# Extra dense matmuls ahead of and among the short one-hot matmuls of a graph kernel's adjacency stage

## The chip, the cores and the metric

One core of one Trainium2 chip. The metric is the device time of one execution in microseconds; the kernel before takes 3345.05 us (median of 3 runs, 3342.34 to 3345.23).

## The reference

Four graph layers with residual connections over 3125 nodes with 128 features and 100,000 edges, which come sorted by target node. Each begins with a layer norm and a ReLU:

```python
x = x + rgcn(h, W[3], root[3], b)        # 3 convolutions, 5 edge types, mean over a node's edges of a type
x = x + h @ W_self.T + b + (sum over edges, both ways, of h[src]) @ W_neig.T + b
x = x + sage(relu(sage(h)))              # 2 convolutions, mean over a node's edges
x = x + gyro(h)                          # a scan over each node's edges with Mobius additions
```

A segment sum over the edges is the core of all of them.

## The kernel before, in words

The kernel turns the segment sums into dense matrix products. It first builds, in DRAM, a count matrix `adj`: for each target node, each of 5 edge types and each of 25 tiles of 128 source nodes, how many edges there are. Six convolution layers then stream `adj` (or its sum over the types, `sum_adj`) back and multiply it with the features (L1176, 128x512 fp16 matmuls). A last stage gathers rows for the scan.

The stages follow one another as separate blocks, with all engines meeting in between: the prologue, the adjacency stage (`build_adjacency`), the six layers, the scan. A block's engines wait for each other only by semaphores.

**The adjacency stage.** For each target node the kernel has a list of up to 64 edges, each with the source's place in its tile (`low_t`) and its tile and type (`code_t`, 125 values). The one-hot matrices of both, 64 edges by 128 and 64 edges by 125, multiplied by each other on TensorE, give that node's counts. The lists of two target tiles lie in partitions 0 to 63 and 64 to 127, so two nodes' matmuls (`j` is 0 and 1) go to the two halves of the array's rows. A node thus costs one matmul of 64 rows, 128 columns of weights and 125 moving columns (L753).

A step `k` handles 32 nodes of both tiles. Its 64 matmuls are issued as four groups `v` of 16 (8 nodes by 2 halves), and each group fills four PSUM banks, two for each half; two groups fill all eight. There are 48 full steps (`SB` is 13: four steps for `s` of 0 to 11) and two with only one half, so 192 groups of 16 and 8 groups of 8 matmuls, 3136 in all.

Who does what, and in which order:
- TensorE (`count`, L741) waits at each step until the step's one-hot matrices are there (semaphore `hot`, L742), and at each group until ScalarE and VectorE have emptied the banks that the group two earlier filled (`by_act`, `by_dve`). The last matmul of a group signals `used`.
- ScalarE empties 13 of the 16 bank pairs of two steps (L664, 128x1000 fp32 to fp16), VectorE the other 3 (L662), one in an even step and two in an odd one.
- VectorE also makes the one-hot matrices for the next step in one of two buffers (L689): first `hot_low`, for which it waits until TensorE has used up the step before the present one; then it empties a bank pair of the present step's group 0; then `hot_code`; then, in odd steps, a bank pair of group 2.
- GpSimd counts the edges of each type (L671, L674) beside the first part of the stage.
- SyncE stores a half of `batch` after each two steps (L772, two transfers of 2,000 KB); the half may be filled again after they have landed.

```python
for k in range(4):
    count(0, k, 2, True)                      # s = 0
with pe.Fori(1, SB - 1) as s:                 # s = 1 .. 11
    for k in range(4):
        count(s, k, 2)
for k in range(2):
    count(SB - 1, k, 1)                       # one half only
```

Of the kernel before, what the change touches and what calls it, by code (L numbers as in the profile page):

```python
# [21 lines left out]
D = 128  # L22
# [17 lines left out]
RW = D + 4  # L40
TW = RW + D
STEPS = 4


TALL = 2
# [102 lines left out]
def build(nc, A, upto=99):  # L148
    ctx = ExitStack()
    FINISHED.clear()  # L150
    with ctx:
# [55 lines left out]
        with ExitStack() as for_adjacency:  # L207
            def sb_for_adjacency(name, shape, dtype):
                return for_adjacency.enter_context(nc.sbuf_tensor(name, shape, dtype))

            low_t = sb_for_adjacency("low_t", [P, SB, P], HF)
            code_t = sb_for_adjacency("code_t", [P, SB, P], HF)
            rel_v = sb_for_adjacency("rel_v", [P, 2 * SB, KB], HF)
            count_to = sb_for_adjacency("count_to", [P, P, OH], HF)
            prologue(nc, A, locals())
            if upto >= 1:
                build_adjacency(nc, locals())
# [396 lines left out]

def build_adjacency(nc, m):

    banks, adj = m["banks"], m["adj"]
    count_to, low_t, code_t, rel_v, cnt, rcnt = (m[k] for k in ("count_to", "low_t", "code_t", "rel_v", "cnt", "rcnt"))
    with stage(nc, "b_") as (sb, sem):

# [24 lines left out]
        def evacuated(s, k, v):  # L645

            if isinstance(s, int) and s == SB - 1:
                on_dve = sum(w <= v for w in LAST_DVE) + k * len(LAST_DVE)
                return s * PER_ACT + (k * EIGHTS + v + 1 - on_dve), s * PER_DVE + on_dve
            return s * PER_ACT + upto_eighth(False, k, v), s * PER_DVE + upto_eighth(True, k, v)  # L650

        def area(v, j):
            at = (v % 2 * 2 + j) * 1024
            return banks[:, at:at + 1024]
# [11 lines left out]
        with programs(nc) as block:  # L666
            @block.gpsimd
            def _(pool):
                c = Tally(pool, counting)
                for r in range(R):  # L670
                    c.chain(pool.tensor_scalar(of_rel[:, :, :], rel_v[:, 0:T, :], float(r + 1), None, ALU.is_equal))  # L671
                    n = KB // 2
                    while n > 1:
                        c.chain(pool.tensor_tensor(of_rel[:, :, 0:n], of_rel[:, :, 0:n], of_rel[:, :, n:2 * n], ALU.add))  # L674
                        n //= 2
                    c.chain(pool.tensor_tensor(cnt[:, :, r], of_rel[:, :, 0], of_rel[:, :, 1], ALU.add))
                assert c.at == COUNTED, c.at
# [61 lines left out]
            @block.tensor  # L739
            def _(pe):  # L740
                def count(s, k, halves, first=False):  # L741
                    pe.wait_ge(hot, s * 8 + (k * 2 + 2))  # L742
                    for v in range(EIGHTS):
                        if not (first and k == 0 and v < 2):
                            at = (s, k, v - 2) if v >= 2 else (s, k - 1, v + 2) if k else (s - 1, 3, v + 2)
                            by_act_at, by_dve_at = evacuated(*at)
                            pe.wait_ge(by_act, by_act_at)
                            pe.wait_ge(by_dve, by_dve_at)
                        for n in range(8):
                            i = v * 8 + n  # L750
                            for j in range(halves):
                                rows = slice(j * KB, j * KB + KB)
                                last = pe.matmul(area(v, j)[:, n * P:n * P + C], hot_low[rows, k % 2, :, i],  # L753
                                                 hot_code[rows, k % 2, :, i], start=True, stop=True)
                        last.then_inc(used, 1)

                for k in range(4):
                    count(0, k, 2, True)
                with pe.Fori(1, SB - 1) as s:
# [3 lines that stand above are left out]
                    count(SB - 1, k, 1)  # L763
# [640 lines left out]
def scan_trips(dve, m, most, most_all, most_one, more_f, ends_f, ends, more_i, twice, total_i, trips_vec, maxed, counted):  # L1404
# [9 lines left out]
    v(dve.tensor_reduce(most_one[:, :], most_all[:, :], AX.X, ALU.max))  # L1414
    v(dve.tensor_scalar(ends_f[:, :], most_all[:, :], float(KB), float(STEPS - 1), ALU.min, ALU.add))
    v.settle()
# [3 lines left out]
    v(dve.tensor_copy(more_i[:, :], more_f[:, :]))  # L1420
    v(dve.tensor_scalar(ends[:, :], ends[:, :], STEPS.bit_length() - 1, None, ALU.logical_shift_right))
    v.settle()

    v(dve.tensor_scalar(trips[:, 0:1], ends[:, 0:1], float(KB // STEPS // 2), None, ALU.min))
    v(dve.tensor_scalar(trips[:, 2 * n + 1:2 * n + 2], more_i[:, :], KB.bit_length() - 1, None, ALU.logical_shift_right))
# [29 lines left out]
def gyro_sum(nc, A, m):  # L1455
# [4 lines left out]
    NP = len(STOPS) + 1  # L1460
    BLOCK = KB // STEPS
    PAIR = 2
# [3 lines left out]
    with stage(nc, "g_") as (sb, sem):  # L1466
        own = sb("own", [P, T, RW], FP)
        own_x = m["base"]
        source, source_a = sb("source", [P, STEPS, T], I32), sb("source_a", [P, 2 * STEPS, TALL], I32)
        ring, ring_a = sb("ring", [P, STEPS, T, RW], FP), sb("ring_a", [P, 2 * STEPS, TALL, RW], FP)  # L1470
        junk = sb("junk", [P, PAIR, T, D], HF)
# [465 lines left out]
```

## Time and profile before

| | |
|---|---|
| median of 3 runs | 3345.05 us |
| the profiled execution's own time | 3347.6 us |
| its span in the profile | 3346.0 us |
| adjacency stage: first one-hot matrix begun | 110.20 us |
| first and last short matmul of it | 117.78 to 521.68 us |
| first matmul of the next stage | 538.40 us |
| TensorE busy over the span | 1832.6 us (55%) |
| VectorE busy | 2012.4 us (60%) |
| ScalarE busy | 740.6 us (22%) |

Times are in microseconds from the span's start. PE is TensorE's matmuls, PEld its weight loads, DVE is VectorE, ACT ScalarE, POOL GpSimd. In a timeline row the first number is the start and the second the length; "x32" is a merged run of 32 instructions. The granted clock is a share of 2.4 GHz: 0.50 is 1.2 GHz, 1.00 is 2.4 GHz, and a value between is a stretch with some of each. Matmuls overlap in the pipeline, so the busy time of many is not their count by the mean of one.

### The profile page before, as it was taken

The numbers are of one execution on the slowest core, as the hardware profiler recorded it, in microseconds if no ns is written. First come the engines' busy times: TensorE is split into PE (matmuls) and PEld (weight loads), VectorE is DVE, ScalarE is ACT, GpSimd is POOL, SyncE is SP. The second block draws the span as 40 slices with busy tenths as digits, with TensorE's granted clock in tenths as the row PEclk, the third lists the DMA queues.
The fourth block names the chain that finished last, engine by engine and source line by source line (L and its number), as shares of the span: only waits on it lengthen the run. The fifth ranks groups of instructions, "written<-read, shape, count | busy, mean of one in ns | idle before, by whom it ended". The sixth has DMA issues, their size and how long they took to land. (4 is left out here: it accounts for less than half of the span.)

```text
span 3346.0 us, 42982 instructions
## 1 busy us (share of the span) xinstructions
PE 1832.6 (55%) x12048; PEld 1011.5 (30%) x12048; DVE 2012.4 (60%) x9226; ACT 740.6 (22%) x1618; POOL 1109.9 (33%) x1136
## 2 busy tenths in 40 slices
PE   1699997999889998999968788000000000000000
PEld 1456554555535554555544344000000000000000
DVE  7787774576534442111135323278888888888886
ACT  1477771000000000001001101022222222222322
POOL 6720000000000002300000004677777777777751
PEclk8555557999989999999979799555555555555555
DMA  3255668999698885988678257322222222222210
GB/s 105 100 245 250 264 264 309 334 332 316 226 319 275 274 274 169 338 273 276 222 232 258 96 184 256 87 55 54 55 55 54 55 55 54 55 55 54 52 39 15
DMA packets 332359, 584.28 MB, mean 175 GB/s; under 512 B 29680, under 2 KB 303406, under 8 KB 325782
## 3 DMA queue, kind: packets, MB, share of 16 engines
q1 hardware_dynamic: 289094, 489.50, 42.2%
q0 software_dynamic: 39168, 90.90, 10.5%
q10 hardware_dynamic: 3920, 2.03, 0.2%
q14 instruction: 129, 1.06, 0.1%
q8 instruction: 48, 0.79, 0.1%
HBM read 454.84 MB, written 127.54 MB: 174 GB/s over the span
## 5 line engine op out<-in xcount | busy, mean ns | idle before, releaser
L1176 PE MATMUL bank<-l_slot,parts 128*128 128x512 f16 (+1 forms) x6300 | 1244.7, 357 | 61.9 <-DMA l_slot<-adj 43.3
L1559 POOL DMA_INDIRECT g_ring<-table,g_source x764 | 726.2, 950 | 261.4 <-issue 235.3
L1176 PEld LDWEIGHTS bank<-l_slot,parts 128*128 128x128 f16 x6300 | 556.6, 99 | 679.8 <-DMA l_slot<-adj 44.6
L753 PE MATMUL bank<-b_hot_code_b,b_hot_low_b 64*128 64x125 f16 x3136 | 380.3, 403 | 40.5 <-ACT b_batch L664 18.0
L1300 DVE SCALAR_TENSOR_TENSOR l_acc<-bank,rcnt,l_acc 128x128 f32<-128x128 f32 x300 | 85.4, 345 | 494.4 <-PE bank L1187 494.2
L1216 ACT ACTIVATE l_sums<-bank,unscales 128x512 f32<-128x512 f32 (+1 forms) x126 | 79.9, 634 | 1313.9 <-PE bank L1176 1313.9
L664 ACT ACTIVATE b_batch<-bank 128x1000 f16<-128x1000 f32 x316 | 295.7, 1002 | 123.8 <-PE bank L753 123.6
L1621 ACT ACTIVATE parts<-g_ring,g_c 128x128 f32<-128x128 f32 x764 | 227.4, 386 | 410.9 <-DVE g_c L1779 410.9
L753 PEld LDWEIGHTS bank<-b_hot_code_b,b_hot_low_b 64*128 64x128 f16 x3136 | 238.6, 148 | 182.0 <-ACT b_batch L664 69.6
L1795 DVE SCALAR_TENSOR_TENSOR bank<-bank,g_ab,parts 128x128 f32<-128x128 f32 x876 | 242.7, 352 | 54.8 <-ACT parts L1621 51.1
L1397 POOL DMA_DIRECT2D sum_adj<-l_total x14 | 11.9, 853 | 721.6 <-DVE l_total L1290 721.6
L1698 DVE CUSTOM_DVE_ANT_0 g_junk_h<-g_ring,g_own 128x128 f16<-128x128 f32 x764 | 212.2, 284 | 48.5 <-DMA g_ring<-table,g_source 48.5
L1375 POOL MEMSET table_sb<- 128x100 f32 x1 | 0.2, 182 | 606.8 <-POOLq L83 606.8
L1706 DVE CUSTOM_DVE_ANT_0 g_junk<-bank,g_ring 128x128 f16<-128x128 f32 x764 | 175.5, 283 | 3.7 <-DVE bank L1795 3.7
L689 DVE TENSOR_TENSOR b_hot_low_b<-count_to,low_t 128x4096 f16<-128x4096 f16 x50 | 122.6, 2452 | 87.1 <-PE bank L753 78.2
L1290 DVE TENSOR_TENSOR l_total<-l_total,l_slot 128x6656 f16<-128x6656 f16 (+3 forms) x56 | 169.6, 3069 | 3.4 <-DMA l_slot<-adj 3.4
L1621 ACT ACTIVATE parts<-g_ring_a,g_c 128x128 f32<-128x128 f32 x112 | 38.8, 394 | 470.1 <-DVE g_c L1779 470.1
L1356 POOL CAST place_i<-place 128x25 int32<-128x25 f32 x1 | 0.2, 205 | 392.1 <-POOLq L83 392.1
L1559 POOL DMA_INDIRECT g_ring_a<-table,g_source_a x112 | 106.4, 950 | 49.5 <-issue 49.5
L689 DVE TENSOR_TENSOR b_hot_code_b<-count_to,code_t 128x4000 f16<-128x4000 f16 x50 | 120.3, 2407 | 0.0
L1270 DVE TENSOR_SCALAR_CACHE_REDUCE l_above<-l_key_all,key 128x3200 f16<-128x3200 f32 x30 | 106.2, 3538 | 10.5 <-DMA l_key_all<-key_row 10.5
L1257 DVE TENSOR_TENSOR l_slot<-l_slot,bank 128x512 f16<-128x512 f16 (+3 forms) x175 | 59.5, 384 | 81.4 <-PE bank L1152 58.9
(279 smaller groups left out, 2036.2 us busy)
## 6 DMA issues: line engine op xcount, KB each, us to landing
l_slot<-adj SPq DMA_DIRECT2D x90, 1664.0 KB, 7.5
l_slot<-adj SPq DMA_DIRECT2D x90, 1536.0 KB, 6.9
adj<-b_batch SPq DMA_DIRECT2D x49, 2000.0 KB, 6.2
l_slot<-sum_adj SPq DMA_DIRECT2D x18, 1664.0 KB, 8.6
l_slot<-sum_adj SPq DMA_DIRECT2D x18, 1536.0 KB, 8.6
g_ring<-table,g_source POOLq DMA_INDIRECT x764, 2.6
sum_adj<-l_total POOLq DMA_DIRECT2D x6, 1664.0 KB, 8.5
l_column<-sum_adj SPq DMA_DIRECT2D x6, 1664.0 KB, 11.8
```

What stands on the lines that cost most here:

```text
L664: eng.activation(to, of, ACT.Copy).then_inc(by_act, 1)
L689: dve.tensor_tensor(to[:, k % 2], count_to[:, 0:n, :], codes[:, bass.ds(s, 1), at:at + OH].broadcast_to([P, n, OH]), ALU.is_equal).then_in ...
L753: last = pe.matmul(area(v, j)[:, n * P:n * P + C], hot_low[rows, k % 2, :, i], hot_code[rows, k % 2, :, i], start=True, stop=True)
L1176: one = pe.matmul(bank, now[:, a, part, :], slot[hb % slots][:, 0:n, (a - a0) * NB:(a - a0 + 1) * NB], start=(k == 0 and a == 0 and part = ...
L1270: dve.tensor_scalar(above[:, :], key_all[:, :], m["key"][:, bass.ds(seq, 1)], None, ALU.is_gt, ALU.add, accum_out=m["place"][:, bass.ds(se ...
L1290: dve.tensor_tensor(to, to, of, ALU.add).then_inc(summed, 1)
L1300: dve.scalar_tensor_tensor(acc[:, t, :], psum[3 + BANK[b]][:, t * D:t * D + D], scale[:, tiles_of(g, k), r][:, t:t + 1] if len(scale.shape ...
L1559: pool.indirect_dma_start(l.ring[:, k, t, :], None, table, bass.IndirectOffsetOnAxis(l.source[:, k, t:t + 1], 0)) \
L1621: one = act.activation(add[:, t, :], l.ring[:, k, t, 0:D], ACT.Copy, scale=gamma[:, t:t + 1])
L1698: one = dve.tensor_tensor_reduce(out=junk_h[:, slot % PAIR, t, :], in0=l.ring[:, slot, t, 0:D], in1=own[:, t, 0:D], scale=1.0, scalar=0.0, ...
L1706: one = dve.tensor_tensor_reduce(out=junk[:, k % PAIR, t, :], in0=u[:, t, :], in1=l.ring[:, k, t, 0:D], scale=1.0, scalar=0.0, op0=ALU.mul ...
L1795: one = dve.scalar_tensor_tensor(u[:, t, :], u[:, t, :], ab[:, 0, t:t + 1], add[:, t, :], ALU.mult, ALU.add)
```

## The change

Only TensorE's program in the adjacency stage changes. It now issues 40 matmuls of an identity matrix (128x128 fp16, made in the prologue) with 512 columns of `parts[0]` (fp16, made in the prologue too) before the first step, with nothing that they wait for. In each group, behind the waits for empty banks and ahead of the group's short matmuls, it issues one such matmul for each half, that is two in a full group and one in the last eight groups. All write into the banks that the short matmuls overwrite afterwards, and nobody reads what they leave. No wait is added or removed: 432 matmuls are added (40, 2 x 192, and 8).

```diff
+RUN_UP = 40
...
-    banks, adj = m["banks"], m["adj"]
+    banks, adj, ident_h = m["banks"], m["adj"], m["ident_h"]
+    dense = m["parts"][0][:, 0:2, :, :].rearrange("p t h d -> p (t h d)")
...
                             pe.wait_ge(by_act, by_act_at)
                             pe.wait_ge(by_dve, by_dve_at)
+                        for j in range(halves):
+                            pe.matmul(area(v, j)[:, 0:4 * D], ident_h[:, :], dense, start=True, stop=True)
                         for n in range(8):
                             i = v * 8 + n
...
                         last.then_inc(used, 1)
 
+                for i in range(RUN_UP):
+                    pe.matmul(area(0, i % 2)[:, 0:4 * D], ident_h[:, :], dense, start=True, stop=True)
                 for k in range(4):
                     count(0, k, 2, True)
```

## Rows read from the trace of the kernel before

**Rows 1.** the page: busy tenths of TensorE and its granted clock, 40 slices of 84 us.
```profile
PE   1699997999889998999968788000000000000000
...
PEclk8555557999989999999979799555555555555555
```

**Rows 2.** busy time by engine and granted clock in a stretch of the stage.
```profile
core 0: us, PE busy (x) PEld busy (x) DVE busy (x) ACT busy (x) POOL busy (x), PEclk, DMA share, GB/s
...
200.00:250.00 50.00, 47.52 (x402) 29.76 (x400) 38.64 (x23) 38.06 (x41) 0.00 (x0) 0.50 0.58 246
```

**Rows 3.** groups by line, 200 to 500 us: count | busy us, mean ns | idle before.
```profile
L753 PE MATMUL bank<-b_hot_code_b,b_hot_low_b 64*128 64x125 f16 x2404 | 285.9, 403 | 14.8 <-ACT b_batch L664 14.8
L664 ACT ACTIVATE b_batch<-bank 128x1000 f16<-128x1000 f32 x245 | 228.3, 1002 | 72.7 <-PE bank L753 72.7
...
L689 DVE TENSOR_TENSOR b_hot_low_b<-count_to,low_t 128x4096 f16<-128x4096 f16 x38 | 87.1, 2293 | 67.8 <-PE bank L753 67.8
L689 DVE TENSOR_TENSOR b_hot_code_b<-count_to,code_t 128x4000 f16<-128x4000 f16 x38 | 84.8, 2232 | 0.0
L662 DVE CAST b_batch<-bank 128x1000 f16<-128x1000 f32 x56 | 66.9, 1195 | 2.5 <-PE bank L753 0.3
```

**Rows 4.** timeline of the steady state: start, length, engine, line, idle before.
```profile
300.85 3.80 PE L753 MATMUL bank<-b_hot_code_b,b_hot_low_b 64*128 64x125 f16 x32 [0.19 <-ACT b_batch L664]
...
304.85 3.81 PE L753 MATMUL bank<-b_hot_code_b,b_hot_low_b 64*128 64x125 f16 x32 [0.20 <-ACT b_batch L664]
```

**Rows 5.** timeline of the stage's first steps.
```profile
112.41 5.32 DVE L689 TENSOR_TENSOR b_hot_code_b<-count_to,code_t 128x4000 f16<-128x4000 f16 x1
...
117.78 3.80 PE L753 MATMUL bank<-b_hot_code_b,b_hot_low_b 64*128 64x125 f16 x32 [16.88 <-DVE b_hot_code_b L689]
...
126.72 4.99 DVE L689 TENSOR_TENSOR b_hot_low_b<-count_to,low_t 128x4096 f16<-128x4096 f16 x1 [1.42 <-PE bank L753]
...
132.97 9.58 PE L753 MATMUL bank<-b_hot_code_b,b_hot_low_b 64*128 64x125 f16 x80 [2.26 <-DVE b_batch L662]
```

**Rows 6.** timeline, weight loads of the 128x512 matmuls at their first start.
```profile
540.08 0.15 PEld L1176 LDWEIGHTS bank<-l_slot,parts 128*128 128x128 f16 x1 [0.28 <-issue]
540.51 0.15 PEld L1176 LDWEIGHTS bank<-l_slot,parts 128*128 128x128 f16 x1 [0.28 <-issue]
```

**Rows 7.** granted clock around that start, stretches of 4 us.
```profile
540.00:544.00 4.00, 4.00 (x13) 1.53 (x12) 1.68 (x2) 0.00 (x0) 0.00 (x0) 0.62 1.07 376
544.00:548.00 4.00, 4.00 (x20) 1.78 (x19) 1.24 (x2) 0.00 (x0) 0.00 (x0) 1.00 1.06 375
```

**Rows 8.** timeline of TensorE alone: other matmuls at both clocks.
```profile
1667.79 10.96 PE L1176 MATMUL bank<-l_slot,parts 128*128 128x512 f16 x50
...
1688.78 2.88 PE L1176 MATMUL bank<-l_slot,parts 128*128 128x64 f16 x50
...
1693.54 1.62 PE L1176 MATMUL bank<-l_slot,parts 128*128 128x64 f16 x50
...
1717.02 4.24 PE L1152 MATMUL bank<-ident_h,l_column 128*64 128x128 f16 x72 [3.37 <-DVE l_slot L1257]
...
1862.50 0.42 PE L1152 MATMUL bank<-ident_h,l_column 128*64 128x128 f16 x4 [4.17 <-DVE l_slot L1257]
1862.86 1.89 PE L1176 MATMUL bank<-l_slot,parts 128*128 128x512 f16 x4
1864.68 0.42 PE L1152 MATMUL bank<-ident_h,l_column 128*64 128x128 f16 x4
```

**Rows 9.** granted clock where TensorE works in bursts, stretches of 4 us.
```profile
1732.00:1736.00 4.00, 1.91 (x22) 0.79 (x20) 0.40 (x2) 0.00 (x0) 0.00 (x0) 1.00 1.10 364
1736.00:1740.00 4.00, 3.59 (x39) 1.92 (x40) 2.52 (x8) 0.00 (x0) 0.00 (x0) 0.71 1.10 338
...
1892.00:1896.00 4.00, 3.13 (x12) 2.50 (x12) 2.98 (x10) 0.80 (x4) 0.00 (x0) 0.50 0.00 0
```

**Rows 10.** the stores of batches, 200 to 500 us.
```profile
DMA to landing us min/median/max: 6.2/8.5/10.7
```

## The prediction

> **What bounds the kernel now.** I read the page first. TensorE's slices and the clock under them [rows 1] show two kinds of busy time: from the third slice to the sixth TensorE is nine tenths busy at a clock of 0.5, that is 1.2 GHz; in the layers behind it is as busy at 2.4 GHz. The first is the adjacency stage, where all of the change lies. The stretches of that stage [rows 2] agree: 47.52 of 50 us busy, VectorE 38.64, ScalarE 38.06, clock 0.50. Then the timeline: runs of 32 short matmuls (two groups) start at 300.85 and 304.85 [rows 4], so a group takes 2.00 us. The run is 3.80 us long with the pipeline's end in it, and 0.19 us of idle before it ended with ScalarE's emptying. Since about 0.17 us of a group is thus wait, its sixteen matmuls issue in 1.83 us. TensorE bounds the stage. In the groups by line [rows 3] ScalarE idles 72.7 us of 300 and VectorE 67.8 us, both for TensorE. The 192 full groups at 2.00 us are 384 us of the 404 us from 117.78 to 521.68.
>
> So the aim can only be a clock of 2.4 GHz, and two questions decide: does it hold, and what is a group worth at either clock?
>
> **The parts and their price.**
>
> One added matmul. Weight loads of the 128x512 matmuls begin at 540.08 and 540.51, 0.43 us apart at 1.2 GHz [rows 6]; at 2.4 GHz fifty such take 10.96 us, 0.22 each [rows 8]. Two per group are 0.85 us or 0.43 us. They stand behind the waits for empty banks, so no work covers them: they delay the group's short ones, `used`, and through it both emptying engines.
>
> Changing between the two shapes. The trace has no 64-row matmul beside a 128x512 one. The nearest rows are the 64-column transposes among 128x512 matmuls: from 1862.50 to 1864.68, 2.18 us, stand four of each [rows 8]. Four dense are 1.71, four transposes 4 x 4.24/72 = 0.24, so 0.23 us is lost on two changes at 1.2 GHz. Bounds are 0 (the short ones hide nothing now, so a weight load may already be paid in the 1.83) and 0.40 (twice the row less a bit). I take 0.20, near the row.
>
> The Trainium skill ("TensorEngine Tiling (Array Packing)", Tiling Modes, Key Properties) says that switching the tiling mode, unlike switching tiles within one, drains TensorE. By that rule each group pays two drains; the row's loss agrees in kind, 0.23 us for two. Without the rule the term would be 0 and the result some 38 us less.
>
> Run-up. TensorE enters about when VectorE does, 110.20; its first short matmul now waits until 117.78 for `hot_code` [rows 5]. The dense run after 538.40 was granted the full clock within the stretch 540 to 544: a mean of 0.62 puts the rise at 543.0, 4.6 us after its start [rows 7]. So eleven matmuls at 0.43 and 29 at 0.22 are 11 us; it ends at 121, 3.3 us after the matrices are ready. Were it all slow, 17 us, it would be 9.5 us.
>
> A group at 1.2 GHz: 1.83 + 0.85 + 0.20 = 2.88 us. The wait for ScalarE is gone, since two emptyings (2 x 0.93 us) fit into one group. That is 0.88 more than 2.00.
>
> A group at 2.4 GHz: no row has 64-row matmuls there. Bounds are 0.92 (half of 1.83) and 1.40 (only the 125 columns speed up, 8 x 0.052). The nearest rows, fifty 128x64 matmuls in 2.88 and 1.62 us [rows 8], give a ratio of 0.56, so 1.03. With 0.43 and 0.15 a group is 1.61 us and a step 6.4. Then VectorE is late next: per two steps it has 2 x (2.29 + 2.23) + 3 x 1.19 = 12.6 us of work [rows 3], in a chain with TensorE (`hot_low` waits for the step before, group 2 for VectorE's emptying). With hand-overs I put a step at 7.6 us instead of 8.0. ScalarE's 13 emptyings take 12.1 us, and the stores land in at most 10.7 us [rows 10], inside two steps.
>
> **Does the clock hold?** The run-up will raise it. Then come the first steps, where GpSimd's counting slows VectorE: `hot_code` takes 5.32 us at 112.41 and `hot_low` 4.99 us at 126.72, instead of 2.23 and 2.29, and TensorE idles 2.26 us before 132.97 [rows 5]. At 2.4 GHz TensorE's work of a step is over a microsecond shorter while VectorE's chain is the same, so this pause grows to 3 us or more. And the clock falls in such pauses although TensorE works on both sides: in 1732 to 1736 it was busy for 1.91 of 4 us, and in the next stretch the clock was down for part (0.71) [rows 9]. So I expect it to fall in the second or third step.
>
> Once down, would the mix raise it again? The rises in this trace follow unbroken dense or transposing work (the 72 transposes at 1717.02 among them) [rows 7, 8]. Work with holes did not raise it: 3.13 of 4 us busy with the clock at 0.50 from 1892 [rows 9]. And 3136 short matmuls at 95% busy never did [rows 2]. Of the 2.88 us of a slow group 1.83 are just those, and 0.85 are dense. I hold that it stays down, and this feeds itself: slow groups dilute the dense ones no less than before.
>
> **Sum of the likeliest case:** 192 x 0.88 = 169 us; the last eight groups 8 x (0.43 + 0.20) = 5; the run-up 3.3; less 6 for about five groups run at 2.4 GHz before the fall (5 x 1.27), less 2.3 for the early pause that slow groups cover. Together +169. On the profiled execution's 3347.6 that is 3516.6, and the median stands 2.6 lower: 3514 us. With the change of shape at 0 it is 3476, at 0.40 it is 3552. Everything behind the stage keeps its time: the idle from 521.68 to 538.40 lies between, and TensorE starts the layer at 1.2 GHz now as well.
>
> **The rivals.**
>
> A: the clock holds at 2.4 GHz (chance 0.20). For it: no pause in the steady state is longer than a fraction of a microsecond, and the dense ones are a quarter of a group. Against it: the early pauses. Worked out: 48 steps x -0.4 = -19, run-up +3.3, the last eight groups -3 (1.83 to 1.40), so -19: 3326 us. The point that decides inside it is the fast group: at 1.61 us VectorE's chain bounds, near 2.0 us (short ones at 1.40) TensorE does again and the gain is gone, up to +12; at best, a step of 7.3, it is -35. The Trainium skill ("TensorE: Matmul & The Clock Gate", Why this matters for your kernels) advises a warm-up of matmuls and no idle gaps between bursts. By that rule alone the stage, which has hardly a gap after its first steps, would run at the full clock and this case would come out; the row of 1732 to 1740 agrees that pauses cost the clock.
>
> B: it falls and rises again and again (0.12): the mix of a slow group is enough in some places. Half of each would be (169 - 19)/2 = +75: 3420 us, anywhere from 3350 to 3475.
>
> C: the added matmuls are hidden, with the clock low (0.02): if the emptying bounded the groups they would fill its wait. Only 0.17 us of each group is wait, so this gives at most 192 x 0.17 = 33 us back and still ends above 3470; for nothing to change they would have to cost nothing.
>
> **How the numbers follow.** The likeliest case has 0.66 and its own range is 3476 to 3552. To leave out no more than 2 in 10 the whole range must reach down through B and into A: 3325 to 3552. About 0.2%, 7 us, is what a measurement here can tell from no change. Faster by more than that: most of A, 0.16. Within: the slow-group end of A and an edge of B, 0.04. Slower: 0.80.
>
> **What would show it.** In the changed kernel's profile: the granted clock at 1.00 from about 115 us, falling between 125 and 140 us with a pause of TensorE ahead of it, then 0.50 to the end of the stage; groups of 2.9 us; the last short matmul near 690 us; ScalarE and VectorE idling for TensorE more than now; all later stages shifted and not longer. I am wrong if the clock stands at 1.00 for most of the stage (then A), if it alternates (then B), or if slow groups are far from 2.88 us (then the price of changing shape is wrong).

## The result and the profile after

The changed kernel takes 3522.49 us (median of 4 runs, 3522.07 to 3524.28) against 3345.14 us in the runs beside it: a ratio of 1.0528 (95% interval 1.0514 to 1.0541), 177 us more. Its profiled execution has a span of 3520.5 us.

The page's slices of the kernel after show the same picture as before [rows 1], only with a longer slow part at the front:

```profile
PE   2799999989997999899996878600000000000000
...
PEclk9655555599998999999998979855555555555555
```

The next block is TensorE's timeline in the first groups of the kernel after (start, length, line, shape, count). L762 is the run-up, L752 the dense matmuls of a group, L757 the short ones:

```profile
119.65 1.03 PE L762 MATMUL bank<-parts,ident_h 128*128 128x512 f16 x4
120.51 0.59 PE L752 MATMUL bank<-parts,ident_h 128*128 128x512 f16 x2
121.04 1.99 PE L757 MATMUL bank<-b_hot_code_b,b_hot_low_b 64*128 64x125 f16 x16
122.96 0.60 PE L752 MATMUL bank<-parts,ident_h 128*128 128x512 f16 x2
...
125.95 2.00 PE L757 MATMUL bank<-b_hot_code_b,b_hot_low_b 64*128 64x125 f16 x16
127.89 1.03 PE L752 MATMUL bank<-parts,ident_h 128*128 128x512 f16 x2
128.85 1.99 PE L757 MATMUL bank<-b_hot_code_b,b_hot_low_b 64*128 64x125 f16 x16
130.78 1.03 PE L752 MATMUL bank<-parts,ident_h 128*128 128x512 f16 x2
```

And its granted clock in stretches around the fall, and in the steady state (busy us and counts of PE, PEld, DVE, ACT, POOL, then the clock, DMA share, GB/s):

```profile
124.00:126.00 2.00, 2.00 (x18) 0.92 (x16) 2.00 (x2) 0.55 (x2) 1.91 (x2) 1.00 0.00 0
126.00:128.00 2.00, 2.00 (x18) 1.20 (x18) 0.42 (x1) 1.43 (x2) 2.00 (x1) 0.86 0.00 0
128.00:130.00 2.00, 2.00 (x12) 0.86 (x13) 0.00 (x0) 1.90 (x2) 2.00 (x1) 0.50 0.00 0
...
200.00:250.00 50.00, 50.00 (x313) 21.96 (x310) 27.29 (x16) 26.94 (x29) 0.00 (x0) 0.50 0.41 175
```

Two things are to be read here. First, the clock fell at about 127.4 us (a mean of 0.86 over 126 to 128), inside the short matmuls of the third group, and TensorE was busy for all of the stretch before it and all of the one behind: no pause. Second, look at the distances between starts. At the full clock the two dense matmuls shrink (120.51 to 121.04), but sixteen short ones last from 121.04 to 122.96, 1.92 us; behind the fall they last from 128.85 to 130.78, 1.93 us. **The short matmuls do not run any faster at 2.4 GHz.** That was not seen in the kernel before, which never ran them at that clock, and it decides what the change could have brought.

The steady state of the kernel after, TensorE's matmuls alone, answers to [rows 4], and the waits in 200 to 500 us (who waited for whom: us, times, longest) show who idles:

```profile
302.18 1.04 PE L752 MATMUL bank<-parts,ident_h 128*128 128x512 f16 x2
...
303.15 2.01 PE L757 MATMUL bank<-b_hot_code_b,b_hot_low_b 64*128 64x125 f16 x16
...
305.09 1.03 PE L752 MATMUL bank<-parts,ident_h 128*128 128x512 f16 x2
```

```profile
ACT b_batch L666 <- PE bank L757: 139.6, 104, 1.9
DVE b_hot_low_b L691 <- PE bank L757: 94.8, 26, 5.5
```

A group takes 2.91 us (302.18 to 305.09) instead of 2.00, TensorE waits for nobody, and ScalarE idles 140 of 300 us for it where it idled 72.7 [rows 3].

### The profile page after: what moved, and what is told of

Read it like the earlier page. It is cut to its first block and busy times, and to the rows that moved or that the text cites. A ratio compares the mean times of both kernels' runs of the same rounds, so it can differ in the third digit from the quotient of the medians.

```text
span 3520.5 us, 43846 instructions
## 1 busy us (share of the span) xinstructions
PE 2037.8 (58%) x12480; PEld 1032.3 (29%) x12480; DVE 2008.6 (57%) x9226; ACT 748.9 (21%) x1618; POOL 1099.1 (31%) x1136
## 5 line engine op out<-in xcount | busy, mean ns | idle before, releaser
L757 PE MATMUL bank<-b_hot_code_b,b_hot_low_b 64*128 64x125 f16 x3136 | 400.9, 404 | 0.0
L666 ACT ACTIVATE b_batch<-bank 128x1000 f16<-128x1000 f32 x316 | 304.0, 1001 | 289.4 <-PE bank L757 289.4
L757 PEld LDWEIGHTS bank<-b_hot_code_b,b_hot_low_b 64*128 64x128 f16 x3136 | 229.1, 150 | 242.6 <-issue 162.7
L752 PE MATMUL bank<-parts,ident_h 128*128 128x512 f16 x392 | 202.2, 617 | 0.0
L664 DVE CAST b_batch<-bank 128x1000 f16<-128x1000 f32 x76 | 91.1, 1199 | 92.9 <-PE bank L757 92.9
```

The lines of the kernel that those rows point to most:

```text
L664: eng.tensor_copy(to, of).then_inc(by_dve, 1)
L666: eng.activation(to, of, ACT.Copy).then_inc(by_act, 1)
L752: pe.matmul(area(v, j)[:, 0:4 * D], ident_h[:, :], dense, start=True, stop=True)
```

## The experiments

### Taking the change apart

Four kernels, each the changed one with one thing different, say what the run-up, the dense matmuls and the clock are each worth.

**The run-up alone**: the two dense ones of each group are left out.

```diff
-                        for j in range(halves):
-                            pe.matmul(area(v, j)[:, 0:4 * D], ident_h[:, :], dense, start=True, stop=True)
```

> Theory (the sixteen short matmuls take about 1.93 us at either clock, so only the dense ones' own time and the slow clock they run at count): the run-up ends some 3 us after the matrices are ready, the groups stay at 2.00 us, total 3345 + 3 = 3348 us; the clock is 1.00 at the first groups and they take 1.8 to 1.9 us all the same. Rival (short matmuls gain from the clock, the prediction's 1.03 us): the groups under a clock of 1.00 are 1.0 to 1.2 us long where nothing else holds them up.

Measured: 3343.48 us against 3345.38, ratio 1.0000 (0.9990 to 1.0009). The run-up costs nothing that can be told, and brings nothing. Its first short matmuls, in the timeline of this kernel, with the clock in three stretches of 2 us:

```profile
119.06 5.58 PE L755 MATMUL bank<-b_hot_code_b,b_hot_low_b 64*128 64x125 f16 x48
```

```profile
118.00:120.00 2.00, 2.00 (x16) 0.97 (x15) 2.00 (x1) 0.00 (x0) 1.92 (x2) 1.00 0.00 0
120.00:122.00 2.00, 2.00 (x20) 1.34 (x18) 1.32 (x2) 0.90 (x1) 1.92 (x2) 0.99 0.00 0
122.00:124.00 2.00, 2.00 (x20) 1.41 (x18) 2.00 (x2) 1.20 (x3) 1.84 (x3) 0.50 0.00 0
```

Forty-eight short matmuls, the first half of that time at a clock of 1.00, take 5.58 us with the pipeline's end, 1.8 us per sixteen: as at 0.50. And here too the clock falls, at 122.0, under unbroken short work. The late start is made up within two steps, since it only fills waits for VectorE that were there before (1.31 us ahead of 122.89 and 2.26 us ahead of 132.97): the run of eighty behind them begins 22.79 us after VectorE's first one-hot operation, and in the kernel before 22.77 us.

**No run-up**: the loop over `RUN_UP` is left out, the two per group stay.

> Theory: the two dense ones per group never raise the clock by themselves; 0.50 in the whole stage, groups of 2.90 us from the first, total within 3 us of the changed kernel (3520 us). Rival (the mix of a slow group is enough in some places, the run-up was only started badly): the clock rises in places and the total is below 3480 us.

Measured: 3518.57 us, ratio 1.0521 (1.0504 to 1.0539). The clock is 0.50 in every stretch of the stage. So two dense matmuls per sixteen never raise it, and the run-up's rise was worth nothing either: without it the kernel is 4 us below the changed one. "It was only started badly" is out.

**One dense matmul per group** instead of two (`range(1)` for `range(halves)`).

> Theory (a dense matmul is 0.43 us at 1.2 GHz, the change of shape about 0.1 us per group, the short ones 1.93 us): groups of 2.47 us, 192 x 0.47 + 3 + 8 x 0.45 = +97 us, 3442 us. Rival (most of the price is the change of shape, paid once however many dense ones there are): 3500 us or more.

Measured: 3440.24 us, ratio 1.0285 (1.0268 to 1.0302), +95 us. TensorE's timeline of this kernel:

```profile
301.33 2.00 PE L757 MATMUL bank<-b_hot_code_b,b_hot_low_b 64*128 64x125 f16 x16
303.26 0.61 PE L752 MATMUL bank<-parts,ident_h 128*128 128x512 f16 x1
303.80 2.00 PE L757 MATMUL bank<-b_hot_code_b,b_hot_low_b 64*128 64x125 f16 x16
```

A group is 2.47 us. So the second dense matmul costs 2.91 - 2.47 = 0.44 us, its own length at 1.2 GHz, and what is left when dense ones and the 1.83 us of sixteen short ones are taken off is the same in both, 0.21 and 0.23 us. That is the price of changing the shape twice at 1.2 GHz.

**Four dense matmuls per group**, with the run-up.

```diff
-                        for j in range(halves):
-                            pe.matmul(area(v, j)[:, 0:4 * D], ident_h[:, :], dense, start=True, stop=True)
+                        for j in range(2 * halves):
+                            pe.matmul(area(v, j % halves)[:, 0:4 * D], ident_h[:, :], dense, start=True, stop=True)
```

> Theory: the clock may hold at 1.00 with twice the dense work; if it does, a group is 1.93 + 4 x 0.22 + 0.1 = 2.9 us and the total about that of the changed kernel, 3515 to 3530 us, although the clock is full; if it falls as before, a group is 3.76 us and the total about 3685 us. Rival (short matmuls gain from the clock): with the clock held a group is 1.03 + 0.86 + 0.15 = 2.04 us and the total near 3355 us.

Measured: 3524.38 us, ratio 1.0536 (1.0518 to 1.0553). Windows and TensorE's timeline of this kernel:

```profile
300.00:400.00 100.00, 100.00 (x690) 50.10 (x688) 52.63 (x31) 53.83 (x57) 0.00 (x0) 1.00 0.39 164
```

```profile
300.15 1.04 PE L752 MATMUL bank<-parts,ident_h 128*128 128x512 f16 x4
301.12 2.01 PE L757 MATMUL bank<-b_hot_code_b,b_hot_low_b 64*128 64x125 f16 x16
303.06 1.04 PE L752 MATMUL bank<-parts,ident_h 128*128 128x512 f16 x4
```

This is the kernel in which the idea of the change works: the clock is 1.00 from 120 us until past 600 us. And it is as slow as the changed kernel. Sixteen short ones take 1.94 us (301.12 to 303.06), and four dense ones at 2.4 GHz cost what two cost at 1.2.

### Why the short matmuls ignore the clock

A pair of short matmuls (the two halves of the rows) follows the next every 0.23 us at either clock: sixteen pairs take 3.80 us, of which the last one's own 0.40 us [rows 3, 4], so fifteen distances are 3.40 us; at the full clock eight pairs take 1.99 us, so seven are 1.59 us. This distance between starts is called the pitch below. 125 columns at 1.2 GHz would be 0.104 us. Two properties set these matmuls apart from those that do speed up [rows 8]: they use 64 rows each, and both operands, the weights `hot_low` and the moving operand `hot_code` (the 125 columns that stream through), are read at every 32nd fp16 element, 64 bytes apart, because both are kept with the node as the last index. Four kernels tell the two apart. In each, the reads of other elements or other rows give other counts than the reference's; the number of matmuls and of their columns is the same.

```diff
-                                last = pe.matmul(area(v, j)[:, n * P:n * P + C], hot_low[rows, k % 2, :, i],
-                                                 hot_code[rows, k % 2, :, i], start=True, stop=True)
+                                last = pe.matmul(area(v, j)[:, n * P:n * P + C],
+                                                 hot_low[rows, k % 2].rearrange("p a b -> p (a b)")[:, i * P:i * P + P],
+                                                 hot_code[rows, k % 2].rearrange("p a b -> p (a b)")[:, i * C:i * C + C],
+                                                 start=True, stop=True)
```

**Contiguous operands in the kernel with four dense ones:**

> The kernel with four dense per group, whose clock stays full, with the short matmuls reading both operands as contiguous columns instead of every 32nd (so its counts are not the reference's). Theory R (sixteen short ones stay at 1.9 us because each uses 64 rows of the array): sixteen still take 1.9 us, 3524 us. Rival S (because their operands lie 64 bytes apart): sixteen take 1.0 to 1.1 us, a group 2.0 us, about 3355 us.

**Contiguous operands in the kernel before:**

> The kernel before with the same contiguous operands, no dense matmuls (counts not the reference's). Theory R: groups stay at 2.00 us, 3345 us. Rival S: TensorE's part of a group shrinks below 1.8 us and VectorE's chain sets the step, 7.3 to 7.7 us: 3310 to 3335 us.

**All 128 rows in the kernel before**, operands as they were:

```diff
-                                rows = slice(j * KB, j * KB + KB)
+                                rows = slice(0, P)
```

> The kernel before with each short matmul on all 128 rows, operands as before 64 bytes apart, still sixteen per group (each bank gets the sum of the two nodes' counts, so the output is not the reference's). Theory R: the weight load now hides, sixteen take 16 x 0.107 = 1.7 us at 1.2 GHz, the clock rises by itself to 1.00 and they take about 0.95 us; VectorE's chain sets the step at 7.3 to 7.6 us, 3310 to 3325 us. Rival S: no gain from the full clock, sixteen take 1.9 us or more, 3345 us or above.

**Both at once, in the kernel before:**

> Both at once: all 128 rows and contiguous operands (output not the reference's). Theory R: as with all rows alone, within 3 us of it. Rival S: this one is the fast one, 3310 to 3325 us, and the one with all rows alone is not.

Measured, in this order: 3312.19 us (ratio 0.9895, 0.9879 to 0.9912), 3279.18 (0.9794, 0.9778 to 0.9810), 3652.60 (1.0910, 1.0892 to 1.0928) and 3290.46 (0.9828, 0.9812 to 0.9845). Theory R, which I had ranked first, falls on all of them; rival S stands, and where it missed it was too timid. TensorE's timelines, first of the four dense ones with contiguous operands:

```profile
301.77 0.63 PE L757 MATMUL bank<-b_hot_code_b,b_hot_low_b 64*128 64x125 f16 x16
302.43 1.04 PE L752 MATMUL bank<-parts,ident_h 128*128 128x512 f16 x4
```

of the kernel before with contiguous operands (clock 0.50), with the idle in brackets and what ended it:

```profile
300.96 1.02 PE L753 MATMUL bank<-b_hot_code_b,b_hot_low_b 64*128 64x125 f16 x16 [1.02 <-ACT b_batch L664]
...
302.69 1.02 PE L753 MATMUL bank<-b_hot_code_b,b_hot_low_b 64*128 64x125 f16 x16 [0.71 <-DVE b_batch L662]
```

and of all rows with operands 64 bytes apart:

```profile
299.80 12.41 PE L753 MATMUL bank<-b_hot_code_b,b_hot_low_b 128*128 128x125 f16 x54
```

Contiguous 64-row pairs have a pitch of 0.10 us at 1.2 GHz, and sixteen take 1.02 us with the pipeline's end; at 2.4 GHz they take 0.63 us, so these do follow the clock. With the step kept and all rows used, 54 take 12.41 us, 0.23 us each where a pair took that: the cost sits on each matmul's reading and has nothing to do with the rows. With the step gone, TensorE does not bound the stage any more: it idles for ScalarE and VectorE, and 68 us are gained at half the clock. The kernel with contiguous operands and four dense ones, at the full clock, is 33 us slower than the one with neither: even then the dense matmuls do not pay. Why all rows and contiguous comes out 11 us above 64 rows and contiguous was not followed up; its sixteen take 1.07 us where the clock is 1.00, and 32 take 3.48 us where it has fallen.

The same kernels say something about the clock. Stretches of the three that were made from the kernel before: 64 rows and contiguous, all rows and 64 bytes apart, all rows and contiguous (busy us and counts of PE, PEld, DVE, ACT, POOL, then the clock, DMA share, GB/s):

```profile
300.00:400.00 100.00, 60.95 (x974) 46.75 (x976) 93.41 (x55) 92.25 (x101) 0.00 (x0) 0.50 0.75 317
300.00:400.00 100.00, 100.00 (x445) 66.19 (x444) 42.97 (x24) 43.54 (x46) 0.00 (x0) 0.50 0.33 142
300.00:400.00 100.00, 67.77 (x968) 58.52 (x966) 90.83 (x54) 90.04 (x98) 0.00 (x0) 0.95 0.72 307
```

TensorE is busy without a break in the second and stays at 0.50; in the third it is idle for a third of the time and has 0.95, with no dense matmul added. So its busy time in the profile does not tell which clock it is granted.

### Which operand, and can it be had for real?

**Only the moving operand contiguous**, then **only the weights** (one line of the diff above each, in the kernel before; other counts again):

> The kernel before, with only the moving operand (125 columns of hot_code) read contiguously, the weights still every 32nd element (counts not the reference's). Theory M (the moving operand's step sets the 0.23 us pitch of a pair: 125 columns at 1.8 ns): pitch falls to about 0.10 us, 3279 us as with both contiguous. Rival W (the weight load's step sets it): pitch stays 0.23 us, 3345 us. Both in part: pitch 0.12 to 0.2 us.

> The kernel before, with only the weights (128 columns of hot_low) read contiguously (counts not the reference's). Theory M: pitch stays 0.23 us, 3345 us. Rival W: pitch about 0.10 us, 3279 us. If the two reads are slow each for itself and overlap, neither this nor the run with the moving operand alone gains.

Measured: 3279.67 us (0.9803, 0.9787 to 0.9819) and 3338.05 us (0.9975, 0.9964 to 0.9987). TensorE's timelines, with the moving operand contiguous and then with the weights contiguous:

```profile
301.90 1.06 PE L753 MATMUL bank<-b_hot_code_b,b_hot_low_b 64*128 64x125 f16 x16 [1.02 <-ACT b_batch L664]
```

```profile
302.98 3.66 PE L753 MATMUL bank<-b_hot_code_b,b_hot_low_b 64*128 64x125 f16 x32 [0.30 <-ACT b_batch L664]
```

The moving operand is all of it but for a small rest: contiguous weights shorten 32 short ones only from 3.80 to 3.66 us and bring 8 us.

The matrices are built by VectorE, which writes runs over the nodes; a contiguous layout would have it write with the node outermost. Two layouts between the two were tried, both with the reference's counts.

**In pairs of nodes:**

```diff
-        hot_low = sb("hot_low_b", [P, 2, P, OH], HF)
-        hot_code = sb("hot_code_b", [P, 2, C, OH], HF)
+        hot_low = sb("hot_low_b", [P, 2, OH // 2, P, 2], HF)
+        hot_code = sb("hot_code_b", [P, 2, OH // 2, C, 2], HF)
...
-                    dve.tensor_tensor(to[:, k % 2], count_to[:, 0:n, :],
-                                      codes[:, bass.ds(s, 1), at:at + OH].broadcast_to([P, n, OH]),
+                    shape = [P, OH // 2, n, 2]
+                    dve.tensor_tensor(to[:, k % 2], count_to[:, 0:n, 0:2].unsqueeze(1).broadcast_to(shape),
+                                      codes[:, bass.ds(s, 1), at:at + OH].rearrange("p o (a b) -> p (o a) b", b=2)
+                                      .unsqueeze(2).broadcast_to(shape),
...
-                                last = pe.matmul(area(v, j)[:, n * P:n * P + C], hot_low[rows, k % 2, :, i],
-                                                 hot_code[rows, k % 2, :, i], start=True, stop=True)
+                                last = pe.matmul(area(v, j)[:, n * P:n * P + C], hot_low[rows, k % 2, i // 2, :, i % 2],
+                                                 hot_code[rows, k % 2, i // 2, :, i % 2], start=True, stop=True)
```

> The reference's counts again: both one-hot matrices are kept in pairs of nodes (OH/2 blocks of n x 2), so VectorE still writes pairs of neighbours in the same time and TensorE reads every 2nd element, 4 bytes apart instead of 64. Theory (the step in bytes is what costs, and 4 bytes cost little): pair pitch 0.10 to 0.13 us, VectorE's one-hot ops 2.2 to 2.3 us, 3279 to 3290 us. Rival 1 (any step but one costs the full price): 3345 us. Rival 2 (VectorE loses its speed on runs of two: one-hot ops of 4.3 us, a step of 10 us or more): 3440 us or above.

Measured: 3389.91 us, ratio 1.0129 (1.0112 to 1.0146). TensorE's half of the theory holds and VectorE's doesn't. The groups by line of this kernel, 200 to 400 us, and two lines of its timeline:

```profile
L690 DVE TENSOR_TENSOR b_hot_code_b<-count_to,code_t 128x4000 f16<-128x4000 f16 x24 | 87.2, 3631 | 0.0
L755 PE MATMUL bank<-b_hot_code_b,b_hot_low_b 64*128 64x125 f16 x1460 | 86.9, 303 | 115.0 <-DVE b_batch L662 93.7 <-DVE b_hot_code_b L690 17.6 <-ACT b_batch L664 3.4
```

```profile
300.21 1.02 PE L755 MATMUL bank<-b_hot_code_b,b_hot_low_b 64*128 64x125 f16 x16 [0.16 <-ACT b_batch L664]
...
303.48 1.86 PE L755 MATMUL bank<-b_hot_code_b,b_hot_low_b 64*128 64x125 f16 x32 [2.26 <-DVE b_batch L662]
```

With 4 bytes from column to column sixteen matmuls take 1.02 us, as with contiguous ones. But VectorE's one-hot operation takes 3.63 us instead of 2.23, between the two values that I had named, and it sets the step: from 300 to 400 us VectorE is busy for 100.00 of 100 us.

**Only `hot_code`, in blocks of eight nodes** (the same edit with 8 for 2, `hot_low` left as it was):

> The reference's counts: only hot_code is kept in blocks of eight nodes (OH/8 blocks of 125 x 8), so TensorE reads its moving columns 16 bytes apart and VectorE writes runs of eight; the weights stay 64 bytes apart. Theory (cost by bytes between moving columns, about 1.8 ns for 64, so below the 0.83 ns of a column at 1.2 GHz for 16; VectorE's loss is per run, 1.35 us for 2,000 runs of two, so 0.35 us for 500 of eight): pair pitch 0.10 to 0.11 us, hot_code 2.6 us, total 3290 to 3300 us. Rival (16 bytes cost as much as 64): pitch 0.23 us, 3345 us or above.

Measured: 3345.70 us, ratio 1.0007 (0.9998 to 1.0016). The rival. Groups by line of this kernel, 200 to 400 us, and one run of TensorE's timeline:

```profile
L695 DVE TENSOR_TENSOR b_hot_code_b<-count_to,code_t 128x4000 f16<-128x4000 f16 x25 | 55.8, 2231 | 0.0
```

```profile
302.84 3.86 PE L759 MATMUL bank<-b_hot_code_b,b_hot_low_b 64*128 64x125 f16 x32 [0.15 <-ACT b_batch L664]
```

VectorE loses nothing on runs of eight (2.23 us), and TensorE gains nothing: 16 bytes cost as much as 64, so the price does not grow with the distance from 16 to 64. The Trainium skill ("SBUF — State Buffer", Door 1: The DMA port swizzle) says that SBUF is read in lines of 16 bytes, that at least two reads must fall into a line for full bandwidth, and that a read that goes to a new line pays. By that rule every column pays with a step of 16 or 64 bytes and not with one of 4; the kernel before and the last two agree (sixteen matmuls in 1.83, 1.83 and 0.83 us, without the pipeline's end). The same note puts the step that is still free at up to 8 elements of bf16, and there the measurement decides: 8 elements of fp16, 16 bytes, paid the whole price. By the rule of two reads, blocks of four, 8 bytes apart, would still be fast for TensorE. That, and whether VectorE keeps its 2.23 us on runs of four, is open: it wasn't tried.

So no version that computes the reference's result and beats the kernel before was found here. How much there is to gain is shown: 66 us, with `hot_code` contiguous, as long as VectorE writes it so in the same 2.23 us, which none of these kernels shows.

## Why the prediction was right, and where it was not

It foresaw 3514 us with a range down to 3325 and up to 3552; measured are 3522.5. The large term, a slow group, holds; the price of a fast group does not, nor does the reason for which the clock falls.

- **A slow group**, 2.88 us: measured 2.91. The change of shape, put at 0.20 us from the row of the transposes [rows 8], is 0.21 to 0.23 us by the kernels with one and with two dense matmuls. The Trainium skill ("TensorEngine Tiling (Array Packing)", Key Properties), by whose rule a change of tiling mode drains the engine, agrees with a loss that is the same with one dense matmul and with two.
- **The run-up**, 3.3 us late: the first group began 10.5 us after the run-up did, against 7.6 us of waiting for the matrices before, so 2.9. With groups of 2.00 us the early waits for VectorE take that up, and alone it could not be told from nothing.
- **The clock falls and the mix of a slow group does not raise it again**: so it was, and without the run-up it was never raised.
- **Why it falls was wrong.** I had it fall in a pause of TensorE for VectorE, in the second or third step, as the row of 1732 to 1740 suggested [rows 9]. It fell in the first step, inside the third group, with no pause at all. Two dense matmuls for sixteen short ones did not keep it, four did. Nor do pauses alone hold it down, as the row from 1892 had suggested [rows 9]: contiguous matmuls on all rows had 0.95 with TensorE busy for 67.77 of 100 us. What sets these cases apart for the clock was not separated and stays open.
- **A fast group, 1.61 us, was the step that failed.** It rested on the short matmuls' shrinking from 1.83 to 1.03 us, by the ratio of the 128x64 ones [rows 8], and even the pessimistic bound, 1.40, was too low. Measured: 1.92 us, so a fast group is 2.46. With the clock held, rival A would not have given -19 us but 192 x 0.46 = +88. The kernel with four dense ones shows it in the whole: full clock, +179 us. The nearest row was no near one: those matmuls read contiguous columns, these don't. Since rival A's gain could not come about, the 0.16 for faster was too much, and the lower end of the range, 3325, had nothing under it. The forecast came out near although this step failed, because the clock fell so early: in the likeliest case the step stood for 6 us of 169.
- **Sum:** 192 x 0.91 = 175, the last eight groups 5 (each 2.47 instead of 1.83), the run-up 3, less 1 for three fast groups, less 3 for the two early waits of 1.31 and 2.26 us, which the slow groups cover: 179 against the 177 measured. The forecast's 169 was low by the 0.03 us per group and by taking 1.27 us off for each of five fast groups where it was 0.45 for each of three. What lies behind the stage kept its time: from the first 128x512 matmul of the layers to the end it is 2807.6 us before and 2805.3 us after.

## What to carry to other kernels

Before buying a faster clock for matmuls, find out whether their pitch follows the clock at all: columns divided by 1.2 GHz was 0.104 us here and the pitch of a pair 0.23, and that difference was in the profile before. A pitch well above the column time says that something else is the limit; here it was the distance between the elements of the moving operand, which cost 66 us of the kernel and could not be seen in any busy share. Work that keeps the clock up must be paid from what the clock saves, and here that was nothing.

## What the runs showed of the hardware that I had not expected

- Matmuls of 125 columns whose moving operand's elements lie 64 bytes apart have a pitch of 0.23 us: a pair on 64 rows each with the granted clock at 0.50 and at 1.00, a single one on 128 rows at 0.50. At 16 bytes it is 0.23 us too (64 rows, 0.50). At 4 bytes or contiguous it is 0.104 us at 0.50.
- For contiguous ones the Trainium skill ("TensorE: Matmul & The Clock Gate", Back-to-back issue gap) gives the number of columns by 1.2 GHz as the distance of back-to-back matmuls at that clock, which is 0.104 us; the runs agree. The 0.23 us of the others is 2.2 times that.
- VectorE's comparison of 4,000 fp16 elements takes 2.23 us in runs of 32 and of 8 and 3.63 us in runs of 2.
- The clock fell from 1.00 to 0.50 while TensorE was busy without a break in three kernels (with two dense matmuls per sixteen short ones, with one, and under short ones alone), and with four per sixteen it stayed at 1.00 for 480 us.
- Short matmuls on all 128 rows, 64 bytes apart, kept TensorE busy for 100 of 100 us at a clock of 0.50; contiguous ones on all rows were busy for 67.77 of 100 us at 0.95.
